# A graph convolution with a mixture of experts on one core: branch order, result banks, copies and list checks rearranged

**Profile.** How to read it: one execution, slowest core, us unless ns; L and a number is a source line. 1 busy time by engine, 2 the same in 40 slices (tenths; PEclk the granted TensorE clock), 3 DMA queues, 4 the chain that set the end, 5 groups by cost and what they waited for, 6 DMA issues and landing times.

```text
span 341.3 us, 7475 instructions
## 1 busy us (share of the span) xinstructions
PE 320.2 (94%) x2029; PEld 177.3 (52%) x2030; DVE 218.3 (64%) x793; ACT 195.9 (57%) x545; POOL 70.1 (21%) x67
## 2 busy tenths in 40 slices
PE   7999999999999999899999959689999999999972
PEld 3557566576666657578777623333333433333320
DVE  3999999999999981456566637434444455544340
ACT  3978879789789877453543232325444455555420
POOL 1300000000000007600000003774333323333331
PEclk9999999999999999999999996989999999999999
DMA  7930000000000039996001497664112111111110
GB/s 225 370 94 0 3 0 0 0 0 0 0 0 0 0 109 388 386 386 214 31 33 62 99 393 242 201 186 124 56 59 61 51 51 61 51 61 47 62 50 0
DMA packets 16919, 35.47 MB, mean 104 GB/s; under 512 B 1798, under 2 KB 2602, under 8 KB 16894
## 3 DMA queue, kind: packets, MB, share of 16 engines
q1 hardware_dynamic: 13134, 24.40, 20.4%
q0 software_dynamic: 3616, 10.57, 10.0%
q10 hardware_dynamic: 144, 0.20, 0.3%
HBM read 29.98 MB, written 6.30 MB: 106 GB/s over the span
## 4 chain that ended last, share of the span: by engine, by line
PE 78%; issue 5%; DMA 4%; DVE 3%; POOL 1%; ACT 1%; POOLq 1%; ACTq 0%; DVEq 0%; SPq 0%
PE bankB L1467 15%; PE bankA L1467 12%; PE bankA L1283 12%; PE bankA L1220 10%; PE bankB L1245 10%; PE bankC L1264 9%; DMA node_rows<-xrow 3%; PE bankC L1490 2%; PE bankT L1458 2%; PE bankR L1203 1%; PE bankT L1310 1%; PE bankT L1231 1%; DMA mid<-node_rows,node_i 1%; PE bankR L1318 1%; PE bankA L1347 1%
## 5 line engine op out<-in xcount | busy, mean ns | idle before, releaser
L801 DVE TENSOR_SCALAR ring<-tabs,lists 128x280 bf16<-128x280 f16 x330 | 79.7, 286 | 1.2
L536 ACT ACTIVATE ring<-tabs,lane_half 128x128 bf16<-128x128 f16 x208 | 65.8, 394 | 0.0
L1283 PE MATMUL bankA<-beta,lhs 128*128 128x512 f32 x200 | 53.3, 405 | 0.0
L1467 PE MATMUL bankA<-w_sb,part 128*64 x112 | 50.6, 593 | 2.2 <-DVE xrow L1132 2.2
L1469 PE MATMUL bankA<-xrow,part 128*64 128x512 f32 x112 | 50.6, 593 | 0.0
L1220 PE MATMUL bankA<-ring 128*128 128x280 bf16 (+27 forms) x603 | 46.1, 228 | 0.5 <-DVE ring L801 0.5
L691 ACT COPY xrow<-w_sb 128x2048 f32 (+1 forms) x14 | 25.8, 1842 | 36.0 <-PE bankB L1469 29.0
L682 ACT ACTIVATE part<-bankC,b1T 128x64 f32<-128x64 f32 x112 | 24.6, 329 | 30.9 <-PE bankC L1490 30.0
L1220 PEld LDWEIGHTS bankA<-ring 128*128 128x128 bf16 x603 | 40.2, 97 | 3.6 <-DVE ring L801 0.9
L1283 PEld LDWEIGHTS bankA<-beta,lhs 128*128 128x128 f32 x200 | 35.3, 189 | 6.3 <-issue 0.2
L496 POOL DMA_INDIRECT result<-mid,out_i x14 | 24.6, 1758 | 65.6 <-DVE mid L1118 65.6
(11 more groups left out here) (170 smaller groups left out, 459.9 us busy)
## 6 DMA issues: line engine op xcount, KB each, us to landing
w_sb<-in_L_ffn_W SPq DMA_DIRECT2D x16, 1024.0 KB, 13.1
node_rows<-xrow SPq DMA_DIRECT2D x10, 257.0 KB, 3.6
xrow<-in_x SPq DMA_DIRECT2D x9, 256.0 KB, 7.1
w_graph<-in_L_gnn_wn SPq DMA_DIRECT2D x4, 256.0 KB, 5.9
w_graph<-in_L_gnn_wc SPq DMA_DIRECT2D x1, 1024.0 KB, 6.8
tabs<-tables POOLq DMA_DIRECT2D x1, 348.0 KB, 6.8
bias_b<-in_L_gnn_bias POOLq DMA_DIRECT2D x1, 256.0 KB, 5.5
mid<-node_rows,node_i POOLq DMA_INDIRECT x14, 3.9
```

The lines of the kernel that those rows point to most:

```text
L536: last = nc.scalar.activation(ring[:, r, 0:P], iota16[:, 0:P], ACT.Sign, scale=-1.0, bias=lane_half[:, bass.ds(i * TPC + r, 1)])
L801: last = V.tensor_scalar(ring[:, r, P:OH], iota16[:, :], key[:, bass.ds(i * TPC + r, 1)], 1.0 if r in on_act else 2.0, ALU.is_equal, ALU.mult)
L1283: last = mm(bankA[par][:, :], lhs[:, par, d, :], beta[:, a, d, :], start=d == 0 and a == 0, stop=True, skip_group_check=True)
L1467: mm(bank[0:U, :], tokens[:, c * P:c * P + U], own[:, bass.ds(at + c * H, H)], start=c == 0, stop=c == KC - 1, skip_group_check=True)
```

**Starting point.**

- time, median of 3 runs: 344.17 us (342.74 to 345.1)
- the profiled execution: its time, its span: 343.18 us, 341.3 us
- busy: TensorE matmuls: 320.2 us (94%)
- busy: VectorE: 218.3 us (64%)
- busy: ScalarE: 195.9 us (57%)
- busy: GpSimd: 70.1 us (21%)
- chain that ended last: PE 78%, issue 5%, DMA 4%, DVE 3%

**Computes.**

```
x, src, dst                                # 1250 tokens x 512; 41250 edges sorted by dst
xn = layernorm(x)
x  = x + xn @ wc + segment_sum((xn @ wn)[dst], src) / counts + bias
t  = layernorm(x)
p  = softmax(t @ Wr + br)                  # 8 experts; G = max(p), e = argmax(p)
h1 = relu(t @ W1[e] + b1[e])               # 512 x 512 for each expert
x  = x + G * (h1 @ W2[e] + b2[e])
```

**Modification.** Five parts. In every engine's branch the general path now stands first, under `If(slow != 0)`, and the usual one in its `Else` (SP, GpSimd, ScalarE, VectorE, TensorE; the paths' contents stay, but for the lines shown). ScalarE copies the turned tokens of group 1 ahead of the first relu. The results of `down` alternate between two banks. The last copy of W2 is made in two halves. The checks of the lists stand in block 2, which is taken out of the loop, where they stood in the last block; the wait on them releases the loads of W1 of experts 1 to 7. With these, `sums` of block 1 turns the tokens of block 0 after all its own matmuls.

```diff
-            with pe.If(slow == 0):          # the same on sp, pool, act, dve
+            with pe.If(slow != 0):
...
+            with pe.Else():
...
             xs_evac(0)
             later = w1_copy(1)
+            xs_evac(1)
             relu(0, own).then_inc(s("hT_ready"), 1)
-            xs_evac(1)
             xs_evac(2)
...
-                    if g == 7 and final:
+                    if g == 7 and third:
 
                         dve.wait_ge(s("keys_out"), 3)
                         ch.link(V.tensor_scalar(missed, key, float(WC), None, ALU.is_ge))
...
-            with dve.Fori(2, NT - 1) as i:
+            body(2, third=True)
+            with dve.Fori(3, NT - 1) as i:
                 body(i)
...
                     wait_for(dve, s("x1_kept"), i)
+                    wait_for(dve, s("xn2_ready"), i)
...
-                V.scalar_tensor_tensor(y_out, bankA[0][:, :], gate_s[:, j:j + 1], rows[:, j, 0:H], ALU.mult,
+                V.scalar_tensor_tensor(y_out, bankA[j % 2][:, :], gate_s[:, j:j + 1], rows[:, j, 0:H], ALU.mult,
...
+            def last_w2():
+
+                e = dve.value_load(exp_i[0:1, UN - 1:UN], min_val=0, max_val=NEXP - 1)
+                n = KC * H // 2
+                dve.wait_ge(s("y_half"), 1)
+                V.tensor_copy(w2s[:, 0:n], w2_sb[:, bass.ds(e * (KC * H), n)]).then_inc(s("w2s_half"), 1)
+                dve.wait_ge(s("y_done"), R - 1)
+                V.tensor_copy(w2s[:, n:], w2_sb[:, bass.ds(e * (KC * H) + n, n)]).then_inc(s("w2s_ready"), 1)
...
                 add_b2(j - 1)
+                if j == R - 1:
+                    last_w2()
                 result(j - 1)
-                w2_copy(j)
+                if j < R - 1:
+                    w2_copy(j)
...
-                        if d == (HB + 1 if i < NT - 1 else 3) and i >= 1:
+                        if d == NT - 1:
+                            last.then_inc(s("sums_done"), 1)
+                        if d == (NT - 1 if i == 1 else HB + 1 if i < NT - 1 else 3) and i >= 1:
                             second_turn(i - 1)
-                    last.then_inc(s("sums_done"), 1)
...
-                wait_for(pe, s("y_ready"), j)
-                both(bankA[0], hidT, e * (KC * H), w2_sb, w2s).then_inc(s("y_done"), 1)
+                if not isinstance(j, int) or j >= 2:
+                    pe.wait_ge(s("y_ready"), j - 1)
+                both(bankA[par], hidT, e * (KC * H), w2_sb, w2s).then_inc(s("y_done"), 1)
...
+            pe.wait_ge(s("w2s_half"), 1)
+            pe.wait_ge(s("hT_half"), 1)
+            pe.wait_ge(s("y_ready"), R - 2)
+            both(bankA[1], hidT, e * (KC * H), w2_sb, w2s, 0, KC // 2)
             pe.wait_ge(s("w2s_ready"), R)
-            pe.wait_ge(s("hT_half"), 1)
-            pe.wait_ge(s("y_ready"), R - 1)
-            both(bankA[0], hidT, e * (KC * H), w2_sb, w2s, 0, KC // 2)
             pe.wait_ge(s("hT_ready"), R)
-            both(bankA[0], hidT, e * (KC * H), w2_sb, w2s, KC // 2, KC).then_inc(s("y_done"), 1)
+            both(bankA[1], hidT, e * (KC * H), w2_sb, w2s, KC // 2, KC).then_inc(s("y_done"), 1)
```

More of the change, by code:

```diff
@@ L312, in build @@
             beta_whole beta_stored wide_loaded slow_lists dve_lists col_ready got_rows wide_ready edge_summed slow_x1
-            w1s_ready w2s_ready""".split()
+            w1s_ready w2s_ready w2s_half""".split()
         S = {n: sem(n) for n in names}
@@ L394, in load_w2 @@
                 sp.dma_start(w2v[:, e], W2[e].rearrange("(k p) n -> p k n", p=P)).then_inc(s("w2_loaded"), 16)
[L395 to L407, removed]
+            with sp.If(slow != 0):
                 sp.wait_ge(s("lhs_ready"), 3)
@@ L422, in _ @@
                     load_w2(e)
+            with sp.Else():
+                after_ring()
+                with sp.Fori(0, NT - 1) as i:
+                    store_row(i)
+                sp.wait_ge(s("sums_half"), 1)
+                for e in range(NT * H // (KC * H)):
+                    load_w2(e)
+                sp.wait_ge(s("sums_done"), NT)
+                for e in range(NT * H // (KC * H), W2_LATE - 1):
+                    load_w2(e)
+                store_row(NT - 1)
+                load_w2(W2_LATE - 1)
             sp.nop()
@@ L455, in _ @@
             slow = pool.value_load(flag_i[0:1, 0:1], min_val=0, max_val=1 << 30)
-            with pool.If(slow == 0):
-                pool.nop()
-            with pool.Else():
+            with pool.If(slow != 0):
                 pool.wait_ge(s("beta_stored"), 16 * NT)
@@ L474, in _ @@
                         gather(t, h)
+            with pool.Else():
+                pool.nop()
             pool.nop()
@@ L644, in _ @@
             slow = act.value_load(flag_i[0:1, 0:1], min_val=0, max_val=1 << 30)
-            with act.If(slow == 0):
+            with act.If(slow != 0):
+                second_norm(0)
+                parts_copy(0)
+                with act.Fori(1, NT) as i:
+                    second_norm(i)
+                    parts_copy(i)
+            with act.Else():
                 def block_out(i, par, first=False, final=False):
@@ L656, in _ @@
                 parts_copy(NT - 1)
[L657 to L662, removed]
             act.nop()
@@ L778, in add_alpha, with body @@
                                 bankC[:, :], ALU.add).then_inc(s("alpha_added"), 1)
-            def body(i, first=False, second=False, final=False):
+            def body(i, first=False, second=False, third=False, final=False):
                 on_act = ACT_TILES_0 if first else ACT_TILES
@@ L941, in _ @@
             slow = dve.value_load(flag_i[0:1, 0:1], min_val=0, max_val=1 << 30)
[L942 to L977, removed]
+            with dve.If(slow != 0):
                 dve.wait_ge(s("lhs_ready"), 3)
@@ L1036, in _, with two_counts, graph_out @@
                 dve.wait_ge(s("ranked"), NT - 2)
+                early_lanes(0, EARLY)
+            with dve.Else():
                 ch.n = 0
-                early_lanes(0, EARLY)
+                c = Chain(dve, s("dve_fast"))
+                def two_counts(i):
+                    dve.wait_ge(s("counts_done"), i // 2 + 1)
+                    V.tensor_tensor(counts[:, i:i + 2], bankA[2][:, i:i + 2], padding[:, i:i + 2],
+                                    ALU.add).then_inc(s("counts_read"), 1)
+                    dve.wait_ge(s("counts_read"), i // 2 + 1)
+                    c.link(V.reciprocal(rcounts[:, i:i + 2], counts[:, i:i + 2]))
+                def graph_out(i):
+                    dve.wait_ge(s("sums_done"), i + 1)
+                    wait_for(dve, s("x1_kept"), i)
+                    wait_for(dve, s("xn2_ready"), i)
+                    dve.wait_ge(s("bias_added"), i + 1)
+                    V.scalar_tensor_tensor(part[:, :], bankA[i % 2][:, :], rcounts[:, i:i + 1], X[:, i, 0:H], ALU.mult,
+                                           ALU.add).then_inc(s("x1_ready"), 1)
+                    dve.wait_ge(s("x1_ready"), i + 1)
+                    second_norm(i, c)
+                for i in range(NT):
+                    if i % 2 == 0:
+                        two_counts(i)
+                    if 3 <= i < NT - 1:
+                        choose(i - 3, 1)
+                        add_hot(i - 3)
+                    if i == NT - 2:
+                        dve.wait_ge(s("ranked"), EARLY)
+                        early_lanes(0, EARLY)
+                    if i == NT - 1:
+                        choose(PAIRED, 2)
+                        add_hot(PAIRED)
+                        add_hot(PAIRED + 1)
+                    graph_out(i)
             dve.nop()
@@ L1340, in _ @@
             slow = pe.value_load(flag_i[0:1, 0:1], min_val=0, max_val=1 << 30)
-            with pe.If(slow == 0):
[L1342 to L1369, removed]
-                        if d == (HB + 1 if i < NT - 1 else 3) and i >= 1:
-                            second_turn(i - 1)
-                    last.then_inc(s("sums_done"), 1)
[L1373 to L1387, removed]
+            with pe.If(slow != 0):
                 acc = [bankA[0], bankA[1], bankA[2], bankA[3], bankT]
@@ L1428, in _, with two_counts, sums @@
                        skip_group_check=True).then_inc(s("ranked"), 1)
+            with pe.Else():
+                def two_counts(i):
+                    wait_for(pe, s("counts_read"), i // 2)
+                    for b in range(i, i + 2):
+                        for d in range(NT):
+                            last = mm(bankA[2][:, b:b + 1], adj[:, d, b * P:(b + 1) * P], onesb[:, 0:1],
+                                      start=b == 0 and d == 0, stop=True, skip_group_check=True)
+                    last.then_inc(s("counts_done"), 1)
+                def sums(i):
+                    if i >= 2:
+                        pe.wait_ge(s("x1_ready"), i - 1)
+                    if i == NT - 1:
+                        pe.wait_ge(s("dve_route"), 1)
+                    if i >= 4:
+                        rank(i - 4).then_inc(s("ranked"), 1)
```

(39 more changed lines are left out.)

**Forecast.** TensorE is busy without a gap through the fourteen groups, so time can be won only at the branch, the groups' start and the end. 3.6 + 0.6 + 0.3 - 1.5 = 3.0 us, from 344.2: 341.2 us, range 337.5 to 344.0.

**Outcome.** New time over old: 1.0093, so slower.

The changed kernel took 346.93 us (median of 4 runs, 346.19 to 348.03), the kernel before 343.46 us beside it: a ratio of 1.0093, 95% interval 1.0054 to 1.0133. The forecast was 341.2 us. The profiled execution took 347.35 us, with a span of 345.5 us against 341.3 us.

What follows compares the result with a forecast made beforehand.

Steps and rivals of the forecast that it cites:

- the price of the jump: At the branch, right after the flag: the jump's cost was set even with the 0.8 us saved by turning block 0 later.
- the later turn of block 0: Around the flag: turning block 0's tokens later saves 0.8 us, set against the cost of the jump there.
- the case that it costs 2 us: Strongest way to the other side: jumps cost 2 us at the flag, first product loses all its 3.4 us: 345 us.
- VectorE's stand after the usual path: At the branch: VectorE's 4.64 us, taken for the jump over the general path, goes, but brings only about 0.3 us.
- The first product at half pace: Start of the groups: warm matmuls end some 4 us before tokens arrive; the low clock loses an estimated 1.5 us on average.
- The copy ahead of the relu: Start of the groups: third group's turn starts about 1.9 us sooner and 1.7 us of slow pairs go, about 3.6 us.
- The end: Last product: the halved W2 copy removes its 2.23 us wait, but the one result buffer limits the gain to about 0.6 us.
- The list checks in block 2: In block 2, before the branch: the checks hide behind TensorE, so no time was counted for them.

**Why the prediction was wrong.**

**The main cause.** TensorE's branch now has the general path first, so with the usual inputs TensorE jumps over it right after the flag that says which path to take, in the middle of a stretch where it sets the pace. It got 7 more matmuls out and then stood 6.01 us; the idle time took its clock, and the next 22 matmuls took 7.36 us instead of 5.26. Together that is 8.1 us, and the last token rows left 7.83 us late. With the old order on TensorE alone the kernel took 338.68 us instead of 346.93. With the jump kept but the general path behind it cut to one instruction it took 339.14 us, the wait being 0.67 us. So a jump as such costs next to nothing; the jump over the long path costs the time. With the 4 MB of loads issued after the stall instead of around it the wait was 3.04 us and the time 343.67 us: the loads lengthen the wait, they do not make it.

That TensorE was waiting for instructions is read from the DMA packets; no row of the profile names it. One DMA queue (q8) moves instructions in packets of 16 KB, 11 in the changed kernel and 10 when TensorE's general path is left out, so it serves TensorE. TensorE went on 1.4 us after such a packet had landed (142.51 to 143.88 us), and 1.3 us after one when the loads came later (139.54 to 140.81 us); with the short jump no such packet ran near the flag. The Trainium skill states the mechanism (page "Runtime: NRT & Kernel Launch", section "Instruction fetch mechanics"): a taken branch whose target lies outside what has been prefetched must first fetch it by DMA, on the engine's own queue. The trace agrees that a fetch ends the wait, but not that it comes first: 7 matmuls of the target ran before the wait, so what was missing were the instructions behind them.

**The step that failed** was the price of the jump. The prediction said that the jump now comes right after the flag, and set its cost even with the 0.8 us that the later turn of block 0 (its tokens are turned after block 1's matmuls, no longer between them) was to save; the case that it costs 2 us was only the way to the other side. The place was seen, the size was not: 8.1 us against 0.8, and against 2 in the worst case that was thought of. A row of before had a price to go by, the 4.64 us that VectorE stands at its jump after the usual path. It was read only as time to be won, and little of it, because the gather there waits for the stored token rows anyway; it was not read as what such a jump costs in its new place. On TensorE right after the flag there is no slack, so the wait is paid in full, and the clock comes on top.

That the time still ended within 1% of before is luck: 9.6 us were lost at the branch and in the first product and 5.4 us won elsewhere, where the forecast had 1.5 us lost and 4.5 us won.

**VectorE's stand after the usual path** was taken for the jump over the general path and was said to bring 0.3 us. The stand goes with the new order and comes back, 5.06 us, with the old one. Without it the gather came 1.0 us closer to the last rows.

**The first product at half pace** was put at 1.5 us, the mean of a chance. It came, and took 2.5 us (5.95 against 3.48), since the faster routing left TensorE idle for 3.81 us. Sixteen more unused matmuls brought it back to 3.48 us, and the kernel to 344.69 us. It was not a matter of chance here: every run without VectorE's stand and without more unused matmuls had it (5.04 to 5.95 us), the run with the old order on TensorE alone among them (5.27 us).

**The later turn of block 0**, the 0.8 us against which the jump was set, saved 0.3 us. With all branches in their old order, from the first small matmuls after the flag to the next ones took 7.21 us instead of 7.51, because TensorE now waits 0.68 us for ScalarE's copy of the turned tokens where it waited 0.79 us for VectorE. None of it reached the first product, which started at 215.04 us against 215.03.

**The copy ahead of the relu** was put at 1.9 us for an earlier start of the second product and 1.7 us for its pace. With all branches in their old order, where the first product starts at the same time as before, the second product starts 2.0 us sooner and is 1.7 us shorter: right in both parts.

**The end** (the last W2 copy in halves) was put at 0.6 us and gave 1.7 us. The step that failed there was the landing of the next-to-last scatter, for which the median of 3.6 us was used; the last result could start 2.5 us after that scatter's issue (336.86 to 339.37).

**The list checks in block 2** were said to hide, and they do: the last group of the count matrix starts at 128.81 us against 129.13 before.

So without the jumps the prediction's terms give 3.6 + 0.6 + 0.8 = 5.0 us, and the kernel with the old order in every branch won 4.75 us (343.94 to 339.19): near, but the end gave more than its term and the later turn nothing. The term of the jump at the flag, taken as nothing once the 0.8 us were set against it, was 8.1 us.

**What to carry to other kernels.**

Keep the usual path next to the branch on the engine that sets the pace, or put the branch where that engine waits anyway: the cost of a jump is paid where it stands, and a long one cost 3 to 6 us here. An unexplained "issue" gap after a branch is worth pricing by its own length and moving with the jump, even when it costs nothing where it is seen. And a step made faster ahead of a wait lengthens the idle time there, which can cost the clock of what follows.

**What the runs showed of the hardware that was not expected.**

- With no jump at the flag TensorE stood 0.53 us there, with a jump over one instruction 0.67 us; with a jump over the whole general path 3.04 us at 7 GB/s on the DMAs and 6.01 us at 367 GB/s. In both of the long waits TensorE went on 1.3 to 1.4 us after a 16 KB instruction packet had landed.
- The length of the jump alone does not fix the wait. At the end of the usual path the old order has TensorE jump over the same general path. It stood 1.36 us there in the kernel before and 1.37 us with the old order on TensorE alone, both times until 1.5 us after an instruction packet had landed, and 0.1 us with the old order on every engine, where no such packet ran at that time. Why is not shown.
- The wait does not come at the jump: 7 matmuls of the target ran first, 0.81 us after the ones ahead, and then came the 6.01 us. In the kernel before, VectorE ran three instructions after its jump before it stood 4.64 us; with all branches in their old order it stood 5.06 us right at the jump.
- The same kind of jump on the four other engines at the same flag moved the time by nothing that could be measured (338.68 against 339.19 us).
- After a wait of 3.04 us the 22 matmuls took 6.84 us and after 6.01 us 7.36 us, against 5.26 us: half as long a wait cost three quarters as much clock (1.58 against 2.10 us). The Trainium skill (page "TensorE: Matmul & The Clock Gate", section "Part 1: The HAM clock gate") says that an idle array is gated to half its clock; the granted 0.50 in the first product, the lower of the clock's two levels, after 3.81 us of idle time agrees.
- A scatter of 256 KB landed anywhere from 2.1 to 4.1 us after its issue, so with one buffer the end of the kernel hangs on how soon the next-to-last one lands; here the last result could start 2.5 us after its issue.
